# First LayerNorm moved from GpSimd to ScalarE in a graph convolution and mixture-of-experts kernel

## What was changed

LN1 is computed by ACT from `xhat2` (where x was loaded) and no longer by POOL from `xb`. ACT does the four tiles of the first half after the exponential of conv1's pair 1, and the four of the second half after that of pair 2; for batch 0 it does all eight ahead of the first transposes. The buffer `xb`, its transfers and the waits of the SP queue for them go.

```diff
             def step_loads(b, pieces):
                 load_x(b)
-                copy_x(b)
...
-            def copy_x(b):
-                sp.wait_ge(x_in, (b + 1) * 16)
-                sp.wait_ge(pool_xh1, b * T)
-                sp.dma_start(xb[:].rearrange("p t d -> p (t d)"),
-                             xhat2[:, bass.ds(b * T, T), :].rearrange("p t d -> p (t d)")).then_inc(xb_in, 16)
-
-            sp.dma_start(xb[:], x_v[:, 0:T, :]).then_inc(xb_in, 16)
...
-            def layernorm1(b):
-                pool.wait_ge(dve_rstd, stats_no(0, b))
-                wait(pool, pe_xT, b * 2)
-                pool.wait_ge(xb_in, b * 16 + 16)
-                pool.sem_inc(passed_pool, 1)
-                for t in range(T):
-                    nc.gpsimd.tensor_scalar(xh1[:, t, :], xb[:, t, :],
-                                            rstd[:, 0, t:t + 1], nmr[:, 0, t:t + 1], ALU.mult, ALU.add)\
-                        .then_inc(pool_xh1, 1)
...
             for b in range(NB):
                 if b == NB - 1:
                     scatter(0, range(6))
-                if b > 0:
-                    layernorm1(b)
                 for p in range(PAIRS):
                     mask_odd(b, p, b % 2)
-                    if b == 0 and p == 0:
-                        layernorm1(0)
...
-                            pe.wait_ge(pool_xh1, (i + 1) * T + (u + 1) * QT)
+                            pe.wait_ge(act_xh1, (i + 1) * T + (u + 1) * QT)
...
+            def layernorm1(b, us):
+                wait(act, pe_xT, b * 2)
+                act.wait_ge(x_in, (b + 1) * 16)
+                for u in us:
+                    norm(0, b, u, xh1, act_xh1, x_tile(b))
...
                     if conv1:
                         exps(pair_no(0, i, p), p % 2)
+                    if p in (1, 2) and more:
+                        layernorm1(i + 1, (p - 1,))
                     if p == 3 and at > 1:
                         layernorm2(i - 2, 0)
...
+            layernorm1(0, (0, 1))
             for u in range(2):
                 evac(xT, u, u, pe_xT, u + 1, act_xT)
```

More of the change, by code:

```diff
@@ L79, in gnn_moe_kernel @@
         b1c = sb("b1c", [P, E, FH])
-        xb = sb("xb", [P, T, H])
         xh1 = sb("xh1", [P, T, H])
@@ L182, in gnn_moe_kernel @@
         x_in = sem("x_in")
-        xb_in = sem("xb_in")
         adj_in = [sem(f"adj_in{u}") for u in range(2)]
@@ L203, in gnn_moe_kernel @@
         dve_rstd = sem("dve_rstd")
-        pool_xh1, act_xh2 = sem("pool_xh1"), sem("act_xh2")
+        act_xh1, act_xh2 = sem("act_xh1"), sem("act_xh2")
         xh2_kept = sem("xh2_kept")
@@ L614, in _ @@
             for u in range(2):
-                pe.wait_ge(pool_xh1, (u + 1) * QT)
+                pe.wait_ge(act_xh1, (u + 1) * QT)
                 transposes(xh1, u, u, pe_xT)
```

## The computation

```python
x, adj: (8, 1024, 128) float32, (8, 1024, 1024) int32
x = x + gnn(layernorm(x), adj)        # LN1, the one that the change moves
x = x + ffn(layernorm(x))             # LN2; ffn is a top-2 of 16 experts layer

def gnn(h, adj):                      # two convolutions, elu after each
    masks = [(adj == 1) & (adj != 1), adj == 1]       # the first is all zero
    deg = max(masks.sum(2), 1)
    conv(h) = h @ w_root + b + sum_r (masks[r].T @ h / deg[r]) @ w_rel[r]
```

## Baseline

| what | value |
|---|---|
| median of 3 runs | 595.51 us (594.45 to 597.09) |
| the profiled execution, its own time | 593.95 us |
| its span | 592.2 us |
| PE busy | 467.4 us (79%) |
| DVE busy | 443.2 us (75%) |
| POOL busy | 385.1 us (65%) |
| ACT busy | 342.9 us (58%) |
| LN1 on POOL (L424), 64 tiles | 31.1 us, 498 ns each |
| LN2 on ACT (L743), 56 tiles of the steps, duration of one | 479 ns |
| second copy of x (`xb`), seven times from SBUF | 512 KB, 3.5 us from issue to landing |

### Profiler output for the unedited kernel

The page is one execution under the profiler, slowest core; times in us unless marked ns, Lnnn a source line. Parts: engine busy times, 40 slices in busy tenths (PEclk is TensorE's granted clock), DMA queues, the critical chain, the costliest instruction groups (busy, mean ns, idle before and its releaser), DMA issues.

```text
span 592.2 us, 13199 instructions
## 1 busy us (share of the span) xinstructions
PE 467.4 (79%) x3793; PEld 447.0 (75%) x3793; DVE 443.2 (75%) x1816; ACT 342.9 (58%) x986; POOL 385.1 (65%) x364
## 2 busy tenths in 40 slices
PE   0487898999999977987949779999998998988000
PEld 0476898989998877977848779999988887878000
DVE  2554796989898989888766665554598988989664
ACT  1122436464554524344435356777899999999643
POOL 1865565555454466677777777777777777377770
PEclk9988999999999989999868699999999999999655
DMA  8597877787868681416935346666666667575321
GB/s 197 180 285 253 302 221 261 242 275 237 281 214 303 213 289 69 154 52 226 304 107 153 110 122 183 185 182 181 186 163 187 180 177 189 139 189 138 102 67 44
DMA packets 124117, 111.66 MB, mean 189 GB/s; under 512 B 8048, under 2 KB 110736, under 8 KB 123920
## 3 DMA queue, kind: packets, MB, share of 16 engines
q1 hardware_dynamic: 114112, 93.34, 50.8%
q0 software_dynamic: 8192, 16.79, 10.3%
q10 hardware_dynamic: 1744, 0.69, 0.8%
HBM read 65.18 MB, written 37.75 MB: 174 GB/s over the span
## 4 chain that ended last, share of the span: by engine, by line
PE 30%; DVE 27%; ACT 17%; issue 12%; POOL 6%; DMA 6%; DVEq 0%; SPq 0%; POOLq 0%; ACTq 0%
PE AG L665 9%; PE AG L504 7%; ACT hid L893 6%; PE AG L682 5%; POOL gath L447 4%; ACT gath L866 4%; DVE vv L1024 4%; DMA adj_st<-in_adj 3%; DVE st L967 3%; DMA xhat<-in_x 2%; PE TR L651 2%; DVE sm L1015 2%; PE GP L682 2%; DVE topi L1083 2%; ACT xn L743 2%
## 5 line engine op out<-in xcount | busy, mean ns | idle before, releaser
L447 POOL DMA_INDIRECT gath<-expert_outputs,pos x128 | 131.2, 1025 | 46.2 <-issue 45.9
L437 POOL DMA_INDIRECT expert_inputs<-xhat,pos x128 | 125.9, 983 | 41.1 <-issue 37.7
L665 PE MATMUL AG<-pack,hid 128*128 x768 | 125.2, 287 | 13.1 <-DVE ysb L1303 6.2
L665 PEld LDWEIGHTS AG<-pack,hid 128*128 128x128 f32 x768 | 104.0, 197 | 21.8 <-issue 21.2
L504 PE MATMUL AG<-zp,mask_even 128*128 128x258 f32 (+1 forms) x512 | 79.7, 300 | 10.4 <-DVE vv L1024 8.9
L504 PE MATMUL AG<-zp,mask_odd 128*128 128x258 f32 (+1 forms) x512 | 79.7, 299 | 8.4 <-DVE vv L1024 5.1
L1303 DVE TENSOR_TENSOR ysb<-AG,pack 128x128 f32<-128x128 f32 x192 | 54.5, 284 | 37.6 <-PE AG L665 37.2
L781 ACT ACTIVATE ee<-vv,neg 128x256 f32<-128x256 f32 x64 | 32.6, 509 | 84.0 <-DVE vv L1024 83.2
L893 ACT ACTIVATE hid<-AG,wc 128x128 f32<-128x128 f32 x216 | 66.3, 370 | 23.2 <-PE AG L682 22.9
L414 POOL TENSOR_SCALAR mask_even<-adj_st 128x1024 fp32r<-128x1024 int32 x16 | 48.1, 3007 | 45.1 <-DMA adj_st<-in_adj 33.5
L504 PEld LDWEIGHTS AG<-zp,mask_even 128*128 128x128 f32 x512 | 67.8, 197 | 12.6 <-issue 11.2
(11 more groups left out here) (145 smaller groups left out, 964.9 us busy)
## 6 DMA issues: line engine op xcount, KB each, us to landing
adj_st<-in_adj SPq DMA_DIRECT2D x32, 1024.0 KB, 6.1
expert_inputs<-zero SPq DMA_DIRECT2D x48, 256.0 KB, 8.0
xs<-expert_inputs SPq DMA_DIRECT2D x48, 256.0 KB
expert_outputs<-ysb SPq DMA_DIRECT2D x48, 256.0 KB
xhat<-in_x SPq DMA_DIRECT2D x8, 512.0 KB, 7.5
xhat<-xn SPq DMA_DIRECT2D x8, 512.0 KB, 3.4
out<-h SPq DMA_DIRECT2D x16, 256.0 KB, 2.3
xb<-xhat SPq DMA_DIRECT2D x7, 512.0 KB, 3.5
```

The source lines that it names most:

```text
L437: pool.indirect_dma_start(xs_d[g][:, :], bass.IndirectOffsetOnAxis(ap=pos[:, b, k, t:t + 1], axis=0), xhat2[:, b * T + t, :], None).then_i ...
L447: pool.indirect_dma_start(gath[c % 4][:, t * KSEL + k, :], None, y_d[g][:, :], bass.IndirectOffsetOnAxis(ap=pos[:, n // T, k, n % T:n % T ...
L665: m = nc.tensor.matmul(YB[r % 2][:, 0:H], hid[:, r % 4, half, :], pack[:, bass.ds(e, 1), W2C + half * H:W2C + (half + 1) * H] .rearrange(" ...
```

## Forecast, written ahead of the run

The prediction took no single engine but a chain through all of them to bound the steps. Its terms, 12.5 + 3 - 5 = 10.5 us more, gave 606 us, with a range of 598.5 to 612 us.

## Measured

Change in run time: +1.4%.

The changed kernel takes 601.53 us, the median of 20 runs (597.48 to 607.86), beside 593.5 us for the kernel before, the median of 20 (587.77 to 597.36). The ratio is 1.0142, with a 95% interval of 1.0116 to 1.0167: it is slower by 8.0 us. The profiled execution has a span of 599.2 us, 7.0 us more than the one of before.

A forecast was written before the change was run, and what follows sets the result against it.

The forecast's parts named there:

- The prologue: Start of the kernel: without LN1 on POOL and `xb` ahead of the first adjacency, the first step's wait ends 5 us earlier.
- Steps 0 and 1: First two steps: LN1 tiles added on ACT cost 3 us together, with no LN2 in the chain.
- Steps 2 to 6: Later steps: LN1 halves ahead of `hs` on ACT cost 2.5 us a step, 12.5 us in all.
- The lateness of `hs`: In a step on ACT: `hs` of pair 2 about 1.4 us late, that of pair 3 nearly 3 us.
- The carrier: Behind `hs` in a step: LN2 and the 6.05 us adjacency transfer move as far; DVE absorbs only a part.
- The slack of ScalarE: Over the span: ACT is idle 42%, mostly until `vv`.
- The strongest way to the other side: In the steps: halves fall into ACT's idle times, only the prologue's gain remains, about 590.5 us; faster by over 0.5%: 0.11.
- The cost of a half: On ACT in the steps: four LN1 tiles take 1.63 us, as the same form does, so 3.3 us a step.

## Looking back

### Why the prediction was right, and where one of its steps was not

**The main cause.** The change makes the kernel slower because each half of LN1, four tiles and 1.64 us, stands in ScalarE's order directly ahead of a copy `hs` that VectorE needs at once. VectorE has little idle time in a step (28.3 us busy of 30.9, PE 29.6), and PE waits for its results. In step 4 it waited 5.5 us for `hs` where it had waited 0.9, and the step grew from 30.93 to 34.09 us. With the same halves moved behind that `hs`, ahead of the exponential that waits 1.47 us for `vv` anyhow, steps 2 to 5 took 127.13 us instead of 137.86 (126.00 before the change), and the kernel 585.63 us, ratio to before 0.9876. This shows it as cause: every engine had the same instructions to do.

**The direction and the size.** 606 us was forecast beside 595.5, so 10.5 us more; 601.53 beside 593.5 was measured, 8.0 us more. The sum was built of three terms, which the starts of the steps in one profiled execution of each kernel check one by one:

- *The prologue, 5 us gained:* 3.9 us were. The part of the reason that was taken for small is enough by itself. The forecast took GpSimd's LN1 of 4.32 us, between its first and second mask, for what held up the next load of x, and the half megabyte of `xb` for a small addition. GpSimd's first mask started at 9.53 us instead of 15.73 us once `xb` was not loaded ahead of the first adjacency quarter. With LN1 of batch 0 put back on GpSimd and no `xb`, it was done before the second quarter had landed, and the first step's statistics ended at 31.5 us, beside 31.9 us with LN1 on ScalarE and 35.7 us before. So dropping `xb` is enough by itself; what moving LN1 alone would have given wasn't run. The load of the next x, which was to bring the 5 us, was issued 5.8 us earlier (20.79 beside 26.60 us), but VectorE came to its statistics only 3.9 us earlier, because its masks of the first batch, in its order ahead of them, lasted until 29.5 us.
- *Steps 0 and 1, 3 us lost:* 2.85 us.
- *Steps 2 to 6, 2.5 us lost in each, 12.5 us:* steps 2 to 5 lost 3.09, 3.33, 3.16 and 2.28 us, and step 6 gained 0.80, together 11.1 us. The term was too low for steps 2 to 4, a little too high for step 5 and of the wrong sign for step 6. Step 6 (37.35 us before, 36.55 after) was 35.6 us long with LN1 of the steps back on GpSimd and 35.7 to 38.9 us in the other three kernels tried, so its gain can't be put down to the move to ScalarE; what made it isn't settled.

Together the terms give 10.5 us, and step 8 did start 10.0 us later. That these are so close is in part luck: 1.1 us less was gained in the prologue, and 1.4 us less was lost in steps 2 to 6. The stage behind it, for which the sum had no term, then took 3.0 us less.

**The lateness of `hs`.** The forecast had `hs` of pair 2 about 1.4 us late and that of pair 3 nearly 3 us; in step 4 they started 1.3 and 2.5 us behind the end of PE's pair. This step of the mechanism was right.

**The carrier, the step that failed.** The forecast said that the late `hs` would pass the delay on through LN2 and the adjacency transfer that stands behind its store in the SP queue. The links were there in the chain of before, 6.05 us of transfer, and VectorE did wait for its data by 0.26 us. But in the changed kernel VectorE itself runs late, and the transfer, though issued 2.5 us later into the step, still comes ahead of the mask that needs it. With the store put behind the transfers the kernel took 603.34 us, no less, and the transfer was issued only 0.7 us sooner in the step, because it also waits for a mask of the late VectorE. Even before the change these two ended close together: that mask at 164.87 us, the store's issue at 165.07 us. The delay is handed on by VectorE's own order: two waits of 1.78 and 1.63 us behind the halves, and all that follows them in its queue. A wait of 0.26 us at the end of a chain says that two paths arrive together, not which of them will arrive last once one is lengthened.

**What the forecast did not have.** Part of each step's loss is a second effect. In step 4 the late VectorE lets PE wait 2.03 us for the one-hot sums, instead of 0.4 us, and right after that the granted clock is 1.2 GHz for 3 us (a mean of 0.72 over 6 us); the pair under way takes longer, and VectorE waits another 1.60 us for its `hs`. With the halves behind `hs` the wait is 0.4 us again and the clock 1.00. How much of the loss it is wasn't separated. PE was busy for 123.7 us in steps 2 to 5, beside 117.6 before the change and 117.5 with the halves behind `hs`, for the same matmuls. So an estimate is that up to 6.1 of the 11.9 us lost there come through the clock, if all of PE's longer work delays the step. Both parts go when the halves are moved.

**The slack of ScalarE.** The forecast took ScalarE's idle time for mostly a wait for `vv`; that is 83.2 of 249.3 us, the largest part and not most of it. The strongest way to the other side, that the halves would fall into ScalarE's idle times, 590.5 us, did not come about in the order chosen, though the idle time exists: 1.47 us behind each `hs`, not ahead of it. In the order in which the halves stand behind `hs` it is what happens, and the kernel is 6.7 us faster than before (592.29 beside 585.63).

**The cost of a half** was taken from LN2's row of the same form, 1.63 us, and came out as 1.64. The Trainium skill, ScalarE: Activation LUTs, What ACT_TABLE_LOAD costs, gives 186 ns and 0.833 ns per element, about 93 ns for each [128,1] pointer operand, and an overlap of about 93 ns between instructions back to back: for 128 elements with scale and bias as pointers an estimate of 479 ns, and 386 ns from start to start. The trace agrees: one tile lasts 479 ns, and four take 1.64 us, which is 387 ns from start to start.

**What stays open.** From the start of step 8 to the end the profiled execution of before takes 310.1 us, that of the changed kernel 307.1, those of the four other kernels 308.3 to 308.8. In the changed kernel the last gather of GpSimd started 7.4 us later than before (584.37 beside 576.99), where step 8 started 10.0 us later. This is one execution of each, and whether the 3 us given back belong to the change wasn't tried.

### What to carry to other kernels

Before work is moved to an engine because it is idle, look in its timeline at which instruction each idle time ends. Here the idle time stood between `hs` and the exponential; the same 3.3 us of work in a step cost 3.0 us ahead of `hs` and 0.3 us behind it, on average over steps 2 to 5, although the instructions were the same. Look also at what stands ahead of the first important transfer in a queue: with LN1 of batch 0 still on GpSimd but without the half megabyte of `xb` there, GpSimd's first mask started 6.4 us earlier (9.37 beside 15.73 us), and the first step's statistics ended 4.2 us earlier.

### What the runs showed of the hardware that was not expected

A wait of 2.03 us on PE, begun 6 us after one of 1.19 us had ended, was followed by a granted clock of 0.72 over the next 6 us, and eight matmuls of 1.2 us took 2.05 us; where that wait was 0.4 us, the clock stayed at 1.00 through steps 2 to 5. The length of the wait does not decide it alone: at the start of step 2 PE waited 1.81 us for `vv` in the changed kernel, and eight matmuls soon after took 2.07 us at 1.2 GHz; at the same place of before it waited 1.76 us, and they took 1.21 us at 2.4 GHz.

VectorE's mask, 0.69 us as a rule, took 1.55 us in step 4 of before, where GpSimd's mask had started 0.03 us ahead of it:

```profile
163.29 2.77 POOL L414 TENSOR_SCALAR mask_odd<-adj_st 128x1024 fp32r<-128x1024 int32 x1 [0.64 <-issue]
163.32 1.55 DVE L1062 TENSOR_SCALAR mask_odd<-adj_st 128x1024 fp32r<-128x1024 int32 x1
```

In the changed kernel GpSimd's mask was under way when VectorE's started:

```profile
169.89 3.28 POOL L403 TENSOR_SCALAR mask_odd<-adj_st 128x1024 fp32r<-128x1024 int32 x1 [0.64 <-issue]
171.60 0.69 DVE L1045 TENSOR_SCALAR mask_odd<-adj_st 128x1024 fp32r<-128x1024 int32 x1
```

There VectorE's took its usual 0.69 us, and GpSimd's 3.28 instead of 2.77 us. The Trainium skill, SBUF — State Buffer, SBUF: two separate sides, says that of a VectorE operation in a two-port performance mode and a GpSimd operation the one that starts first gets the shared port pair for the whole instruction, and the other blocks fully. If these masks are such a pair, the measurements differ: GpSimd's started first both times, and VectorE's ended 1.19 us before it in the first case (164.87 beside 166.06 us) and 0.88 us before it in the second. Here one of the two was slowed in part, VectorE's in the first case and GpSimd's in the second.
